# A new order of the stages of all four engines in a four-layer cross-attention kernel

**Profiler page.** The page is one execution under the profiler, slowest core; times in us unless marked ns, Lnnn a source line. Parts: engine busy times, 40 slices in busy tenths (PEclk is TensorE's granted clock), DMA queues, the critical chain, the costliest instruction groups (busy, mean ns, idle before and its releaser), DMA issues.

```text
span 137.5 us, 4193 instructions; the slowest of 8 cores (136.1 to 137.5 us)
## 1 busy us (share of the span) xinstructions
PE 122.8 (89%) x1701; PEld 94.3 (69%) x1710; DVE 100.7 (73%) x203; ACT 81.6 (59%) x158; POOL 72.4 (53%) x71
## 2 busy tenths in 40 slices
PE   0079999999999999789999999799999989998992
PEld 0067878784555899577877786447758968887871
DVE  1996699969779687777867887668668367878651
ACT  3001694976679469785995762737477146766610
POOL 6104490298453899497475850011796802975600
PEclk9999999999999999999999999999999999999999
DMA  3799999999999970000000004000000000000011
GB/s 81 220 269 342 335 288 324 337 356 321 329 330 347 311 216 37 5 0 0 5 5 2 0 5 152 0 5 0 7 0 7 0 5 0 5 0 5 0 43 38
DMA packets 5223, 16.27 MB, mean 118 GB/s; under 512 B 722, under 2 KB 980, under 8 KB 5204
## 3 DMA queue, kind: packets, MB, share of 16 engines
q1 hardware_dynamic: 5192, 16.00, 36.3%
q10 hardware_dynamic: 12, 0.00, 0.0%
HBM read 15.73 MB, written 0.26 MB: 116 GB/s over the span
## 4 chain that ended last, share of the span: by engine, by line
PE 82%; DVE 6%; DMA 4%; issue 3%; POOL 2%; ACT 1%; SPq 0%; DVEq 0%; POOLq 0%
PE ring L483 37%; PE ring L736 9%; PE mix_bank L717 8%; PE expo_bank L678 8%; PE ring L489 7%; DMA staging<-weights 4%; PE ring L726 3%; PE expo_bank L687 2%; PE max_banks L642 2%; DVE shift_in_True L983 2%; PE max_banks L658 2%; POOL expo_lo L1109 2%; PE max_banks L645 1%; PE ring L583 1%; PE max_banks L651 1%
## 5 line engine op out<-in xcount | busy, mean ns | idle before, releaser
L1109 POOL TENSOR_TENSOR expo_lo<-expo,expo_hi 128x512 f16<-128x512 f32 x25 | 29.4, 1185 | 21.2 <-ACT expo_hi L841 14.1
L833 ACT ACTIVATE expo<-expo_bank 128x512 f32<-128x512 f32 x32 | 18.3, 597 | 7.5 <-PE expo_bank L687 7.5
L483 PE MATMUL ring<-ctx_t_hi,w_k_hi 128*128 128x256 f16 x64 | 17.4, 273 | 0.1
L483 PE MATMUL ring<-ctx_t_hi,w_k_lo 128*128 128x256 f16 x64 | 17.4, 273 | 0.0
L483 PE MATMUL ring<-ctx_t_lo,w_k_hi 128*128 128x256 f16 x64 | 17.4, 272 | 0.0
L841 ACT ACTIVATE expo_hi<-expo_bank 128x512 f16<-128x512 f32 x28 | 16.5, 602 | 0.0
L1072 POOL TENSOR_TENSOR w_v_lo<-staging,w_v_hi 128x1024 bf16<-128x1024 f32 x4 | 8.7, 2162 | 8.9 <-ACT w_v_hi L748 7.5
L489 PE MATMUL ring<-staging 128*128 128x256 f32 x32 | 9.8, 473 | 3.5 <-DMA staging<-weights 3.5
L1072 POOL TENSOR_TENSOR w_k_lo<-staging,w_k_hi 128x1024 bf16<-128x1024 f32 x5 | 11.6, 2329 | 1.8 <-ACT w_k_hi L748 1.8
L483 PE MATMUL ring<-w_v_hi,ctx_t_lo 128*128 128x512 f16 x32 | 12.1, 379 | 0.5
L748 ACT ACTIVATE queries_hi<-ring 128x512 f16<-128x512 f32 x8 | 4.8, 594 | 13.0 <-PE ring L489 10.3
(11 more groups left out here) (169 smaller groups left out, 391.1 us busy)
## 6 DMA issues: line engine op xcount, KB each, us to landing
staging<-weights SPq DMA_DIRECT2D x26, 512.0 KB, 12.9
staging<-weights SPq DMA_DIRECT2D x3, 256.0 KB, 11.1
staging<-ctx_turned SPq DMA_DIRECT2D x1, 512.0 KB, 8.4
staging<-x_turned SPq DMA_DIRECT2D x1, 256.0 KB, 2.8
x_in<-x_rows SPq DMA_DIRECT2D x1, 256.0 KB, 11.1
bo<-out_bias SPq DMA_DIRECT2D x1, 256.0 KB, 11.1
out<-x_in SPq DMA_DIRECT2D x2, 128.0 KB, 1.7
tokens<-token_ids ACTq DMA_DIRECT2D x2, 0.1 KB
```

The lines of the kernel that those rows point to most:

```text
L483: mm = nc.tensor.matmul(dst, lhs(a, c), rhs(b, c), start=c == 0 and a + b == 0, stop=c == chunks - 1 and a == 1)
L833: nc.scalar.activation(expo[:, n % P_LANES, :], expo_bank[n % 2][:, :], ACT.Exp).then_inc(exped, 1)
L1109: nc.gpsimd.tensor_tensor(lo, expo[:, n % P_LANES, :], hi, ALU.subtract).then_inc(split_pool, 1)
```

**Timings so far.**

| what | value |
|---|---|
| time, median of 2 runs | 140.42 us (140.03 to 140.81) |
| the profiled execution's own time, and its span on the slowest core | 139.41 us, 137.5 us |
| spans of the 8 cores | 136.1 to 137.5 us |
| TensorE matmul busy | 122.8 us (89%) |
| VectorE busy | 100.7 us (73%) |
| ScalarE busy | 81.6 us (59%) |
| GpSimd busy | 72.4 us (53%) |
| granted TensorE clock, mean | 1.0 |
| share of TensorE in the chain that ended last | 82% |
| DMA share in 20 to 30 us, and in 55 to 75 us | 1.00, 0.01 |

**Reference program.**

```python
q = hidden_states @ Wq
k = encoder_hidden_states @ Wk
v = encoder_hidden_states @ Wv
...
logits = jnp.einsum('bhqd,bhkd->bhqk', q, k) * scale
...
col_bias = col_bias.at[:, token_indices_A].set((-SUPPRESS * suppress_A_in)[:, None])
col_bias = col_bias.at[:, token_indices_B].set((-SUPPRESS * suppress_B_in)[:, None])
logits = logits + col_bias[None, None, :, :]
probs = jax.nn.softmax(logits, axis=-1)
out = jnp.einsum('bhqk,bhkd->bhqd', probs, v)
out = out.transpose(0, 2, 1, 3).reshape(B, HW, HEADS * HEAD_DIM)
out = out @ Wo + bo
out = out + residual
```

```python
xn = rmsnorm(x, norm_w)
q = (xn @ wq).reshape(B, T, N_HEADS, HEAD_DIM)
k = (cond @ wk).reshape(B, S, N_KV_HEADS, HEAD_DIM)
v = (cond @ wv).reshape(B, S, N_KV_HEADS, HEAD_DIM)
...
scores = jnp.einsum('btgrd,bsgd->bgrts', qg, k) * scale
attn = jax.nn.softmax(scores.astype(jnp.float32), axis=-1).astype(q.dtype)
out = jnp.einsum('bgrts,bsgd->btgrd', attn, v).reshape(B, T, N_HEADS * HEAD_DIM)
return residual + out @ wo
```

**Patch.** The lists of all four engines are replaced, nothing else in the kernel. The set of TensorE's stages is the same in another order. The others keep their stages too, but some move from one engine to another: the context (piece 3) is now rounded by ScalarE (`round.3`) and split by VectorE (`prep.3`), GpSimd's list starts with `prep.5`, some `exphi`, `expo`, `shift`, `round` and `prep` stages change hands. Stages are named `name.layer.unit`, a `round` or `prep` stage by its piece; a number after `keys`, `vals` or `proj` is a part of that stage. The order of the loads stays as it is.

The diff, cut to the first lines of each list, the parts around layer 2 and the end of layer 3, and the whole of GpSimd's list:

```diff
@@ -66,62 +66,62 @@
 
 ORDER = {
     "pe": """
-        masks.0 query.0.0 bias.0 query.0.3 query.0.2 query.0.1 keys1.0.1 keys2.0.1 keys3.0.1 keys.0.1 keys1.0.0 keys2.0.0 keys3.0.0
-        keys.0.0 keys1.0.3 keys2.0.3 keys1.0.2 keys3.0.3 keys2.0.2 score.0.0.0 vals1.0.0.0 keys3.0.2 keys.0.3 shift.0.0.0 keys.0.2
-        expo.0.0.0 vals2.0.0.0 vals1.0.1.0 vals2.0.1.0 score.0.0.1 vals3.0.1.0 vals.0.1.0 vals1.0.1.1 shift.0.0.1 vals3.0.0.0
-        expo.0.1.1 turno.0.0.1 mix.0.1.0.0 proj0.0.0 proj1.0.0 mix.0.1.0.1 proj2.0.0 proj.0.0 mix.0.1.1.0 turno.0.1.0 mix.0.1.1.1
+        masks.0 query.0.0 bias.0 query.0.1 query.0.3 query.0.2 keys1.0.0 keys2.0.0 keys3.0.0 keys.0.0 keys1.0.1 keys2.0.1 keys3.0.1
+        keys1.0.3 keys2.0.3 keys.0.1 keys1.0.2 keys3.0.3 keys2.0.2 keys3.0.2 score.0.0.0 keys.0.3 vals1.0.0.0 keys.0.2 shift.0.0.0
+        vals2.0.0.0 expo.0.0.0 vals3.0.0.0 score.0.0.1 vals1.0.1.0 vals2.0.1.0 vals1.0.1.1 vals.0.0.0 shift.0.0.1 expo.0.0.1
+        expo.0.1.1 mix.0.1.0.0 turno.0.0.1 proj0.0.0 mix.0.1.0.1 proj1.0.0 proj2.0.0 proj.0.0 mix.0.1.1.0 turno.0.1.0 mix.0.1.1.1
         turnx.1.0 turno.0.1.1 proj0.0.1 query.1.0 proj1.0.1 proj2.0.1 score.1.0.0 proj.0.1 keys1.3.0 shift.1.0.0 expo.1.0.0
...
-        vals.3.0.0 shift.2.0.1 expo.2.0.1 score.2.0.0 query.2.1 vals1.3.1.1 shift.2.0.0 expo.2.0.0 score.2.1.0 vals2.3.1.1 mix.2.0.1
-        shift.2.1.0 expo.2.1.0 score.2.1.1 vals3.3.1.1 mix.2.0.0 vals.3.1.1 turno.2.0.0 shift.2.1.1 expo.2.1.1 proj.2.0 mix.2.1.0
+        shift.2.0.1 expo.2.0.1 score.2.0.0 query.2.1 vals1.3.1.1 shift.2.0.0 expo.2.0.0 score.2.1.0 mix.2.0.1 vals2.3.1.1 shift.2.1.0
+        expo.2.1.0 score.2.1.1 mix.2.0.0 vals3.3.1.1 vals.3.1.1 shift.2.1.1 turno.2.0.0 expo.2.1.1 mix.2.1.0 proj.2.0 keys1.3.1
     """,
     "act": """
-        query.0.0 query.0.3 round.4 round.6 query.0.2 round.7 query.0.1 round.8 keys.0.1 keys.0.0 round.10 round.9 bias.0 round.11
-        round.12 round.13 keys.0.3 keys.0.2 round.14 expo.0.0.0.0 expo.0.0.0.1 exphi.0.0.0.1 exphi.0.0.0.0 vals.0.1.0 round.17
+        round.3 query.0.0 round.4 query.0.1 round.5 query.0.3 round.7 query.0.2 round.8 keys.0.0 round.9 round.10 keys.0.1 bias.0
+        round.11 keys.0.3 round.12 shift.0.0.0 keys.0.2 expo.0.0.0.0 exphi.0.0.0.0 expo.0.0.0.1 exphi.0.0.0.1 vals.0.0.0 round.15
+        round.17 expo.0.0.1.0 expo.0.0.1.1 round.16 exphi.0.0.1.0 exphi.0.0.1.1 round.20 vals.0.1.0 shift.0.1.0 expo.0.1.0.0
...
-        query.2.1 shift.2.0.0 expo.2.0.0.0 expo.2.0.0.1 exphi.2.0.0.1 expo.2.1.0.0 exphi.2.1.0.0 expo.2.1.0.1 exphi.2.1.0.1
-        turno.2.0.0 vals.3.1.1 expo.2.1.1.0 expo.2.1.1.1 exphi.2.1.1.0 turnx.3.0 exphi.2.1.1.1 keys.3.1 query.3.0.0 turno.2.1.0
+        shift.2.0.0 expo.2.0.0.0 expo.2.0.0.1 exphi.2.0.0.1 shift.2.1.0 expo.2.1.0.0 exphi.2.1.0.0 expo.2.1.0.1 exphi.2.1.0.1
+        vals.3.1.1 turno.2.0.0 expo.2.1.1.0 expo.2.1.1.1 exphi.2.1.1.1 exphi.2.1.1.0 turnx.3.0 keys.3.1 query.3.0.0 turno.2.1.0
...
-        exphi.3.0.1.0 query.3.1.1 shift.3.1.0 expo.3.1.0.0 exphi.3.1.0.0 expo.3.1.0.1 exphi.3.1.0.1 turno.3.0.0 expo.3.1.1.0
-        turno.3.0.3 exphi.3.1.1.0 expo.3.1.1.1 turno.3.0.2 exphi.3.1.1.1 turno.3.1.0 turno.3.1.2 turno.3.1.3
+        exphi.3.0.1.0 exphi.3.0.1.1 query.3.1.1 shift.3.1.0 expo.3.1.0.0 expo.3.1.0.1 exphi.3.1.0.0 exphi.3.1.0.1 turno.3.0.0
+        shift.3.1.1 expo.3.1.1.0 turno.3.0.3 expo.3.1.1.1 turno.3.0.2 exphi.3.1.1.1 turno.3.1.0 turno.3.1.2 turno.3.1.3
     """,
     "dve": """
-        extras.c extras.0 extras.q extras.3 round.3 query.0.0 query.0.3 round.5 prep.5 prep.4 query.0.2 query.0.1 prep.7 prep.8
-        keys.0.1 keys.0.0 prep.10 prep.9 score.0.0.0 shift.0.0.0 keys.0.3 keys.0.2 prep.14 score.0.0.1 round.15 prep.15 vals.0.1.0
-        score.0.1.0 vals.0.0.0 round.16 round.19 prep.16 expo.0.0.1.1 vals.0.1.1 mix.0.0.0.0 round.20 expo.0.0.1.0 vals.0.0.1
+        extras.c extras.0 extras.q extras.3 prep.3 query.0.0 prep.4 query.0.1 query.0.3 round.6 prep.6 prep.7 query.0.2 prep.8
+        keys.0.0 prep.9 keys.0.1 prep.10 score.0.0.0 round.13 keys.0.3 keys.0.2 round.14 prep.13 score.0.0.1 shift.0.0.1 vals.0.0.0
+        score.0.1.0 prep.15 mix.0.0.0.0 expo.0.0.1.0 prep.17 prep.20 exphi.0.1.0.0 vals.0.1.0 exphi.0.1.0.1 round.19 mix.0.0.0.1
...
-        shift.2.0.1 vals.3.0.0 score.2.0.0 exphi.2.0.1.0 query.2.1 score.2.1.0 exphi.2.0.0.0 shift.2.1.0 mix.2.0.1 score.2.1.1
-        mix.2.0.0 shift.2.1.1 turno.2.0.0 vals.3.1.1 proj.2.0 mix.2.1.0 expo.2.1.1.0 turnx.3.0 mix.2.1.1 keys.3.1 query.3.0.0
+        score.2.0.0 exphi.2.0.1.0 expo.2.0.1.0 query.2.1 score.2.1.0 exphi.2.0.0.0 mix.2.0.1 expo.2.0.0.0 expo.2.0.0.1 score.2.1.1
+        mix.2.0.0 shift.2.1.1 vals.3.1.1 turno.2.0.0 proj.2.0 mix.2.1.0 turnx.3.0 keys.3.1 mix.2.1.1 query.3.0.0 turno.2.1.0
...
-        score.3.1.0 mix.3.0.0.1 query.3.1.1 mix.3.0.1.0 score.3.1.1 mix.3.0.1.1 shift.3.1.1 turno.3.0.0 mix.3.1.0.0 turno.3.0.3
+        mix.3.0.0.1 query.3.1.1 mix.3.0.1.0 score.3.1.1 mix.3.0.1.1 turno.3.0.0 mix.3.1.0.0 exphi.3.1.1.0 turno.3.0.3 mix.3.1.0.1
     """,
     "pool": """
-        prep.3 ones.0 ones.1 ones.3 prep.6 prep.11 prep.12 prep.13 expo.0.0.0.1 prep.17 expo.0.0.0.0 expo.0.1.0.0 prep.23 prep.21
-        front.0.0 prep.20 expo.0.1.0.1 front.0.1 expo.0.1.1.0 rms.1.0 prep.28 prep.19 prep.22 rms.1.1 expo.1.0.0.1 prep.24
-        expo.1.0.1.1 prep.26 expo.1.1.0.0 expo.1.1.0.1 expo.1.1.1.0 rms.2.0 rms.2.1 expo.2.0.1.1 expo.2.0.1.0 expo.2.0.0.0
-        expo.2.0.0.1 expo.2.1.0.0 expo.2.1.0.1 prep.27 expo.2.1.1.1 prep.30 front.3.1 expo.3.0.0.0 front.3.0 expo.3.0.0.1
-        expo.3.0.1.0 expo.3.0.1.1 expo.3.1.0.0 expo.3.1.0.1 expo.3.1.1.0 expo.3.1.1.1
+        prep.5 prep.11 prep.12 prep.14 expo.0.0.0.1 expo.0.0.0.0 prep.16 ones.0 ones.1 ones.3 expo.0.1.0.1 expo.0.1.0.0 expo.0.0.1.1
+        front.0.0 prep.21 prep.23 expo.0.1.1.0 expo.0.1.1.1 rms.1.0 prep.28 prep.19 front.0.1 prep.25 rms.1.1 prep.18 expo.1.0.0.1
+        expo.1.0.1.1 prep.24 prep.22 expo.1.1.0.0 expo.1.1.0.1 expo.1.1.1.0 rms.2.0 rms.2.1 expo.2.0.1.1 expo.2.1.0.0 expo.2.1.0.1
+        prep.27 expo.2.1.1.1 expo.2.1.1.0 prep.29 expo.3.0.0.0 expo.3.0.0.1 front.3.0 front.3.1 expo.3.0.1.1 prep.30 expo.3.1.0.0
+        expo.3.1.0.1 expo.3.1.1.0 expo.3.1.1.1
     """,
```

More of the change, by code:

```diff
@@ L68 @@
     "pe": """
-        masks.0 query.0.0 bias.0 query.0.3 query.0.2 query.0.1 keys1.0.1 keys2.0.1 keys3.0.1 keys.0.1 keys1.0.0 keys2.0.0 keys3.0.0
-        keys.0.0 keys1.0.3 keys2.0.3 keys1.0.2 keys3.0.3 keys2.0.2 score.0.0.0 vals1.0.0.0 keys3.0.2 keys.0.3 shift.0.0.0 keys.0.2
-        expo.0.0.0 vals2.0.0.0 vals1.0.1.0 vals2.0.1.0 score.0.0.1 vals3.0.1.0 vals.0.1.0 vals1.0.1.1 shift.0.0.1 vals3.0.0.0
-        expo.0.0.1 vals2.0.1.1 score.0.1.0 vals.0.0.0 vals3.0.1.1 vals.0.1.1 shift.0.1.0 expo.0.1.0 mix.0.0.0.0 vals1.0.0.1
@@ L73 @@
-        vals2.0.0.1 vals3.0.0.1 score.0.1.1 mix.0.0.0.1 vals.0.0.1 small.1 mix.0.0.1.0 turno.0.0.0 small.2 mix.0.0.1.1 shift.0.1.1
-        expo.0.1.1 turno.0.0.1 mix.0.1.0.0 proj0.0.0 proj1.0.0 mix.0.1.0.1 proj2.0.0 proj.0.0 mix.0.1.1.0 turno.0.1.0 mix.0.1.1.1
-        turnx.1.0 turno.0.1.1 proj0.0.1 query.1.0 proj1.0.1 proj2.0.1 score.1.0.0 proj.0.1 keys1.3.0 shift.1.0.0 expo.1.0.0
-        score.1.0.1 keys2.3.0 keys3.3.0 keys.3.0 turnx.1.1 shift.1.0.1 expo.1.0.1 mix.1.0.0 query.1.1 keys1.3.2 keys2.3.2 score.1.1.0
@@ L77 @@
-        vals1.3.1.0 keys3.3.2 vals2.3.1.0 shift.1.1.0 keys.3.2 score.1.1.1 expo.1.1.0 mix.1.0.1 vals3.3.1.0 vals.3.1.0 turno.1.0.0
-        shift.1.1.1 expo.1.1.1 proj.1.0 mix.1.1.0 keys1.3.3 keys2.3.3 keys3.3.3 mix.1.1.1 keys.3.3 turno.1.1.0 vals1.3.0.1
-        vals2.3.0.1 turnx.2.0 vals3.3.0.1 vals.3.0.1 proj.1.1 query.2.0 vals1.3.0.0 vals2.3.0.0 score.2.0.1 turnx.2.1 vals3.3.0.0
-        vals.3.0.0 shift.2.0.1 expo.2.0.1 score.2.0.0 query.2.1 vals1.3.1.1 shift.2.0.0 expo.2.0.0 score.2.1.0 vals2.3.1.1 mix.2.0.1
@@ L81 @@
-        shift.2.1.0 expo.2.1.0 score.2.1.1 vals3.3.1.1 mix.2.0.0 vals.3.1.1 turno.2.0.0 shift.2.1.1 expo.2.1.1 proj.2.0 mix.2.1.0
-        turnx.3.0 keys1.3.1 keys2.3.1 keys3.3.1 keys.3.1 mix.2.1.1 query.3.0.0 turno.2.1.0 query.3.0.1 score.3.0.0 proj.2.1
-        shift.3.0.0 turnx.3.1 expo.3.0.0 score.3.0.1 query.3.1.0 shift.3.0.1 expo.3.0.1 mix.3.0.0.0 score.3.1.0 query.3.1.1
-        mix.3.0.0.1 shift.3.1.0 expo.3.1.0 mix.3.0.1.0 score.3.1.1 turno.3.0.0 mix.3.0.1.1 shift.3.1.1 expo.3.1.1 mix.3.1.0.0
@@ L85 @@
-        turno.3.0.3 proj0.3.0 mix.3.1.0.1 turno.3.0.2 proj1.3.0 turno.3.1.0 mix.3.1.1.0 proj2.3.0 proj.3.0 mix.3.1.1.1 proj0.3.1
-        turno.3.1.2 turno.3.1.3 proj1.3.1 proj2.3.1 proj.3.1
+        masks.0 query.0.0 bias.0 query.0.1 query.0.3 query.0.2 keys1.0.0 keys2.0.0 keys3.0.0 keys.0.0 keys1.0.1 keys2.0.1 keys3.0.1
+        keys1.0.3 keys2.0.3 keys.0.1 keys1.0.2 keys3.0.3 keys2.0.2 keys3.0.2 score.0.0.0 keys.0.3 vals1.0.0.0 keys.0.2 shift.0.0.0
+        vals2.0.0.0 expo.0.0.0 vals3.0.0.0 score.0.0.1 vals1.0.1.0 vals2.0.1.0 vals1.0.1.1 vals.0.0.0 shift.0.0.1 expo.0.0.1
@@ new lines @@
```

(58 more changed lines are left out.)

**Estimate beforehand.** The prediction took TensorE to bound the kernel, with 7.6 us of initial waits unchanged; 140.4 us less 0.8 us of recovered idle time gave 139.6 us, 8 times in 10 within 137.9 to 141.6 us.

**After the run.** The edit cost 0.65% of the run time.

The new order is slower by a little: 141.44 us (median of 22 runs, 140.77 to 142.72) against 140.64 us (median of 21 runs of the kernel before beside them). The ratio is 1.0065, 95% interval 1.0042 to 1.0088, which is 0.9 us. The forecast was 0.8 us faster.

What follows compares the result with a forecast made beforehand.

Steps and rivals of the forecast that it cites:

- all that a new order can reach is about 4.4 us of idle time: TensorE's idle time between the fixed start and the last projection's chain: all that reordering can reach, about 4.4 us.
- The strongest rival: Ahead of 46 us, two VectorE stages come 1.2 us late, each with a mix waiting: about 142.5 us; no separate chance.
- In 8 to 20 us there is nothing to fill: Float32 queries and first keys: TensorE idles 0.06 us in 8 to 20 us, so earlier splits gain nothing.
- The end of layer 0 keeps its order, I leave its 1.4 us: Mix, turn and projection ending layer 0 keep their order nearly word for word, so their 1.4 us idle stays.
- The middle gives back a third of its 2.3 us: Moved low halves, a layer 3 shift on ScalarE and earlier mixes give back 0.8 us of the remaining 2.3 us.
- The entry into layer 3, left at its 0.7 us: Entry into layer 3 keeps its order nearly word for word, so its 0.7 us of TensorE idle time stays.

**Why the prediction was wrong.**

The forecast was 140.4 us less 0.8 us; the kernel took 141.44 us for 140.64, 0.9 us more. The time lies inside the range of 137.9 to 141.6 us, the direction is wrong.

**The main cause was missed.** Beside the values stand columns of ones, which make the softmax's sum, and GpSimd writes them with memsets (the stages `ones.0 ones.1 ones.3`). The new order moves these from near the head of GpSimd's list to a place behind the split of weight piece 16. The first `mix`, the product of exponentials and values in layer 0, needs them. On every core TensorE stands idle 1.70 or 1.71 us ahead of that mix; on the slowest core the second memset ends at 42.06 us and the mix starts at 42.17. With only these stages put at the head, the new order took 139.97 us for 141.02 of the kernel before beside it (ratio 0.9946), where without that it took 141.44 for 140.64 (ratio 1.0065). The ratios differ by 1.2% or 1.7 us, the length of the wait. The same stages put late into the kernel before, with nothing else changed, made a wait of 3.00 us and 145.04 us for 141.02. The move stood in the diff. The prediction put it at nothing without a reason: it followed the splits, halves and shifts and never asked when each small stage that a matmul waits for would come up in its engine's list.

**The step "all that a new order can reach is about 4.4 us of idle time" held only downwards.** It bounds what can be won and says nothing of what can be lost. One stage that had finished 27 us early, moved behind others, cost 1.7 us.

**The strongest rival had the right mechanism and the wrong engine.** It said that stages come late before 46 us, each with a mix waiting and nothing else ready in TensorE's fixed order, worth 2.4 us, and looked for them on VectorE. There was one such stage, on GpSimd, worth 1.7 us. No mix waited for VectorE there: with the ones back at the head of GpSimd's list TensorE idled 0.05 us in 30 to 55 us, so VectorE's two new high halves cost nothing there. Ahead of 30 us two of the eight cores, the two slowest, did wait 0.64 us for a low half of the queries that VectorE made late; in the kernel before, six cores had waited 0.36 to 0.84 us for VectorE there. The rival's sum was also off: two stages of 1.2 us on top of 140.4 us give 142.8 us, and the prediction gave 142.5.

**"In 8 to 20 us there is nothing to fill" was right for what it named and too narrow.** The trace behind it was that of the slowest core, which idled 0.11 us in 8 to 30 us. Other cores of the same execution idled up to 0.92 us there, 0.57 us in the mean, and with the new order it was 0.19 us, in one execution each. Two more executions with the same order ahead of 30 us (but for the ones, at the head) gave 0.31 and 0.47 us, the latter with 2.36 us on one core. So the gain in this stretch is between 0.1 and 0.4 us and in part scatter of the loads.

**"The end of layer 0 keeps its order, I leave its 1.4 us" failed.** TensorE's stages do keep their order, but one stage changed engines: GpSimd and no longer VectorE makes the low half of layer 0's last exponential (`expo.0.1.1.1`), which VectorE had made ahead of a division for which TensorE's last mix waits. The wait went from 0.88 to 0.31 us and the idle time in 55 to 75 us from 1.43 to 0.98 us. With the ones at the head and this one stage given back to VectorE the stretch idled 1.42 us again, and the kernel took 140.37 us for 140.72 (ratio 0.9984).

**"The middle gives back a third of its 2.3 us" failed.** In 75 to 104 us TensorE idled 1.47 us before and 1.46 us after, although three low halves of layer 2 had moved from GpSimd to VectorE. No wait of TensorE there was for GpSimd. The longest, 0.77 us for VectorE's low half of a value product, is as long after the change as before; two waits of 0.18 to 0.20 us for VectorE's divisions went and one of 0.27 us for ScalarE's high half of an exponential came. The entry into layer 3, left at its 0.7 us, lost too: from 104 to 130 us TensorE idles 0.17 us more, for the most part a new wait of 0.16 us for a high half that ScalarE now makes. No run puts this stage back.

In sum by idle time in one execution each: 1.7 us lost to the ones, 0.2 us lost behind 104 us, 0.4 us won ahead of 30 us and 0.45 us at the end of layer 0. That is 1.0 us for the measured 0.9.

**What to carry to other kernels.**

When a static order of several engines is replaced, list for every stage what it waits for, the small ones (memsets, clears, flags) first, and find where each now stands in its engine's list: two memsets of 0.24 us cost 1.7 us because they stood behind a stage that waits for other engines. Here the waits ahead of a mix that the profile puts down to "issue" (1.7 us for the ones, 0.9 us for a division at the end of layer 0) had the same length on every core and were waits for a stage of another engine; so compare the ends of all that the stage waits for. An engine that would wait anyway should be given the stage whose input is ready: putting the more urgent stage, whose input was not ready, ahead of two weight splits left VectorE 1.55 us idle on the core that was followed, and the kernel took 140.77 us for 139.97.

**What the runs showed of the hardware.**

- With the stages of the ones put late into the kernel before, TensorE, otherwise nearly solid, stood idle for 3.00 us ahead of the first mix. On seven of eight cores a stretch of a little over three microseconds at a granted clock of 0.50 (1.2 GHz) went with it. It began between 0.7 us before and 1.2 us after the matmuls started again, so it can lie wholly on matmuls that run. The eighth core kept 1.00 after the same gap, and in the three other executions 3, 5 and 3 cores lost clock. With gaps of 1.71 us, in the new order, the mean clock of a core was 0.997 or more in every execution. The Trainium skill ("TensorE: Matmul & The Clock Gate", Part 1: The HAM clock gate) says that a gate sets the array's clock to 1.2 or 2.4 GHz by how busy the engine was recently. The trace agrees: the level fell to 0.50 around a gap, and matmuls of 512 columns started 0.43 us apart for 0.215. Why cores with the same gap differ no run here shows.
- VectorE and GpSimd slow each other. In the kernel before, two splits on VectorE took 4.30 us on core 0, where GpSimd ran a split of 2.19 us beside them, and 2.36 us on core 6, where GpSimd's split took 3.10 us instead. Core 0 first, then core 6:

```profile
15.16 4.30 DVE L880 TENSOR_TENSOR w_k_lo<-staging,w_k_hi 128x1024 bf16<-128x1024 f32 x2
16.18 2.19 POOL L1072 TENSOR_TENSOR w_k_lo<-staging,w_k_hi 128x1024 bf16<-128x1024 f32 x1
```

```profile
16.27 2.36 DVE L880 TENSOR_TENSOR w_k_lo<-staging,w_k_hi 128x1024 bf16<-128x1024 f32 x2
17.53 3.10 POOL L1072 TENSOR_TENSOR w_k_lo<-staging,w_k_hi 128x1024 bf16<-128x1024 f32 x1 [1.84 <-ACT w_k_hi L748]
```

The Trainium skill ("SBUF — State Buffer", Who interferes with whom) says that a VectorE instruction with two inputs in SBUF contends with a GpSimd instruction that reads SBUF, and that the order of issue decides which of the two is held. The two cores agree, with a split of VectorE alone at about 1.2 us: on core 0 GpSimd's split was issued before VectorE's second one, and VectorE's was long; on core 6 VectorE's second split was running when GpSimd's was issued, and GpSimd's was long.
